# A vision tower's second attention divides its probabilities on GpSimd, with four smaller edits ahead of it

### What is the reference?

```
h = patches(x) @ W + b + pos_emb
h = h + attention(layernorm(h))                  # layer 0, 12 heads

xn = layernorm(h)                                # layer 0: slots, 4 experts x 256 slots
logits   = einsum('bnd,esd->bnes', xn, phi)
dispatch = softmax(logits, axis=1)               # over the 16 tokens of an image
combine  = softmax(logits over e,s together)
slots = einsum('bnd,bnes->besd', xn, dispatch)
y = gelu(slots @ w1 + b1) @ w2 + b2
h = h + einsum('besd,bnes->bnd', y, combine)

xn = layernorm(h)                                # layer 1: low-rank attention, 6 heads of 32
q, k, v = xn @ qA @ qB, xn @ kA @ kB, xn @ vA @ vB
q, k = rotary(q), rotary(k)
att = softmax(causal(q @ k.T / sqrt(32)), axis=-1)
h = h + (att @ v) @ o_w

h = h + routed_experts(layernorm(h))             # layer 1: 2 of 4 groups, 2 of 8 experts in each
```

### Which lines change?

Five edits:

1. Slot weights: GpSimd makes the fourth add too (2 to 1), and DVE takes only the reciprocal. The last tile is no longer on GpSimd: DVE sums its 16 values by one reduction, takes the reciprocal and multiplies.
2. Loads: the eight loads for the second attention are issued by SP at the start of the hidden pieces.
3. Last transposes: those of tile 6 go behind the last projections and the low-rank matmuls, on PE, and their emptying behind the low-rank emptying, on ACT.
4. Semaphores: the ended ones are cleared at the start of the hidden pieces, without a barrier of its own; six that live longer are taken outside the scope.
5. Second attention: DVE takes the reciprocal only (`inverse`), and GpSimd multiplies.

```diff
--- before.py
+++ after.py
@@ -80,11 +80,9 @@
         return sem
 
     @staticmethod
-    def retire(nc):
-
-        nc.clear_and_free_semaphores(Scope.ended)
-        nc.all_engine_barrier()
-        Scope.ended = []
+    def retire(nc, ended):
+
+        nc.clear_and_free_semaphores(ended)
 
     def block(self):
         return self.enter_context(self.nc.Block())
@@ -563,6 +561,13 @@
                 sp.dma_start(qT[KD:KM, b, :], a["mask_q"]).then_inc(mask_in, 16)
             sp.dma_start(kTm[KD:KM], a["mask_k"].unsqueeze(1).to_broadcast([MASKS, HEADS_U, TOKENS])).then_inc(mask_in, 16)
 
+        @block.gpsimd
+        def _(pool):
+            for u in range(TILES):
+                pool.wait_ge(rinv_ready, u + 1)
+                pool.tensor_tensor(prob[:, u % 2], prob[:, u % 2], rinv[:, u % 2, :].unsqueeze(2).to_broadcast([P, HEADS_U, P]),
+                                   ALU.mult).then_inc(prob_ready, 1)
+
         @block.tensor
         def _(pe):
             w.to_low(pe, g, 1, sc[0][:, 0], low_ready)
@@ -716,12 +721,11 @@
                 dve.wait_ge(max_raw, u + 1)
                 dve.tensor_scalar(nmax[:, b, :], nmax[:, b, :], SCALE, None, ALU.mult).then_inc(max_ready, 1)
 
-            def normalize(u):
+            def inverse(u):
                 dve.wait_ge(exp_done, HEADS_U * (u + 1))
+                if u >= 2:
+                    dve.wait_ge(prob_ready, u - 1)
                 dve.reciprocal(rinv[:, u % 2, :], rsum[:, u % 2, :]).then_inc(rinv_ready, 1)
-                dve.wait_ge(rinv_ready, u + 1)
-                dve.tensor_tensor(prob[:, u % 2], prob[:, u % 2], rinv[:, u % 2, :].unsqueeze(2).to_broadcast([P, HEADS_U, P]),
-                                  ALU.mult).then_inc(prob_ready, 1)
 
             def leave_transposed(u):
                 dve.wait_ge(pt_ready, u + 1)
@@ -736,7 +740,7 @@
             maximum(0)
             maximum(1)
             for u in range(TILES):
-                normalize(u)
+                inverse(u)
                 if u + 2 < TILES:
                     maximum(u + 2)
                 leave_transposed(u)
@@ -759,7 +763,7 @@
         dl = s.ps("dl", [P, 2, 512])
         tp = s.ps("tp", [P, 2, 512])
         part = s.sb("part", [P, 2, SLOT_CHUNKS, TILE_IMAGES, 8])
-        half_done, quarter_done, eighth_done = (s.sem(n) for n in ("half_done", "quarter_done", "eighth_done"))
+        half_done, quarter_done, eighth_done, sum_done = (s.sem(n) for n in ("half_done", "quarter_done", "eighth_done", "sum_done"))
         step, cl_ready, lg_ready, cmax_ready, cexp_ready, rz_ready, tp_ready, ct_done, dl_ready, dsub_ready, dexp_ready, \
             dsum_ready, dn_done = (
             s.sem(n) for n in ("step", "cl_ready", "lg_ready", "cmax_ready", "cexp_ready", "rz_ready", "tp_ready",
@@ -847,11 +851,10 @@
             c = Chain(dve, step)
 
             def inverse(i):
-                dve.wait_ge(eighth_done, i + 1)
+                dve.wait_ge(sum_done, i + 1)
                 if i >= 2:
                     dve.wait_ge(dn_done, i - 1)
-                c.after(dve.tensor_tensor(dsum[:, i % 2], part[:, i % 2, :, :, 0], part[:, i % 2, :, :, 1], ALU.add))
-                dve.reciprocal(dsum[:, i % 2], dsum[:, i % 2]).then_inc(dsum_ready, 1)
+                dve.reciprocal(dsum[:, i % 2], part[:, i % 2, :, :, 0]).then_inc(dsum_ready, 1)
 
             def maximum(i):
                 dve.wait_ge(lg_ready, i + 1)
@@ -871,8 +874,15 @@
                     inverse(i - 2)
                 if i + 1 < TILES:
                     maximum(i + 1)
-            for i in range(TILES - 2, TILES):
-                inverse(i)
+            inverse(TILES - 2)
+            last = TILES - 1
+            each, total = by_image(tile(Dn, last)), dsum[:, last % 2]
+            dve.wait_ge(dexp_ready, last + 1)
+            dve.wait_ge(dn_done, last - 1)
+            c.after(dve.tensor_reduce(total, each, AX.X, ALU.add))
+            dve.reciprocal(total, total).then_inc(dsum_ready, 1)
+            dve.wait_ge(dsum_ready, last + 1)
+            c.after(dve.tensor_tensor(each, each, spread(total), ALU.mult))
             dve.wait_ge(rz_ready, TILES)
             c.after(dve.tensor_tensor(zn[:], ze[:], rz[:].unsqueeze(2).to_broadcast([P, TILES, SLOT_E]), ALU.mult))
 
@@ -888,17 +898,19 @@
                 pool.tensor_tensor(sums[:, :, :, 0:4], sums[:, :, :, 0:4], sums[:, :, :, 4:8], ALU.add).then_inc(quarter_done, 1)
                 pool.wait_ge(quarter_done, i + 1)
                 pool.tensor_tensor(sums[:, :, :, 0:2], sums[:, :, :, 0:2], sums[:, :, :, 2:4], ALU.add).then_inc(eighth_done, 1)
+                pool.wait_ge(eighth_done, i + 1)
+                pool.tensor_tensor(sums[:, :, :, 0], sums[:, :, :, 0], sums[:, :, :, 1], ALU.add).then_inc(sum_done, 1)
 
             def normalize(i):
                 pool.wait_ge(dsum_ready, i + 1)
                 pool.tensor_tensor(by_image(tile(Dn, i)), by_image(tile(Dn, i)), spread(dsum[:, i % 2]), ALU.mult).then_inc(dn_done, 1)
 
-            for i in range(TILES):
+            for i in range(TILES - 1):
                 add_up(i)
                 if i >= 1:
                     normalize(i - 1)
-            normalize(TILES - 1)
-            pool.wait_ge(dn_done, TILES)
+            normalize(TILES - 2)
+            pool.wait_ge(dn_done, TILES - 1)
 
 
 def load_image(sp, pieces, n, G, dT, arrived):
@@ -913,19 +925,21 @@
         sp.dma_start(G[rows, :], each).then_inc(arrived, 16)
 
 
-def hidden_pieces(nc, g, Dn, b1, b2_rows, pieces, b_dram, rest):
+def hidden_pieces(nc, g, Dn, b1, b2_rows, pieces, b_dram, w):
 
     WIDE = SLOT_E * HID
     ALL = WIDE + ALL_SLOTS
+    ended, Scope.ended = Scope.ended, []
     with Scope(nc, "hid") as s:
         gp = s.sb("gp", [P, 2, 3, ALL], BF16)
-        rest = rest[:].rearrange("p c d -> p (c d)").rearrange("p (n c) -> p n c", n=3)
+        rest = w.turned[:].rearrange("p c d -> p (c d)").rearrange("p (n c) -> p n c", n=3)
         b1f = s.sb("b1f", [P, 2, WIDE // P])
         bp = s.sb("bp", [P, 3, WIDE // P], BF16)
         gps = [s.ps(f"gps{i}", [P, 2, 512]) for i in range(4)]
         b_in, step, g_ready, one, rest1, two, three_dve, three_pool, b_done, g_out = (
             s.sem(n) for n in ("b_in", "step", "g_ready", "one", "rest1", "two", "three_dve", "three_pool", "b_done", "g_out"))
         out_done = g.g_out
+        Scope.retire(nc, ended)
         block = s.block()
         STEPS = SLOT_E + 1
         steps = [(i, e) for i in range(TILES) for e in range(STEPS)]
@@ -951,6 +965,8 @@
         @block.sync
         def _(sp):
             sp.dma_start(b1f[:, 0, :], b1).then_inc(b_in, 16)
+            for dst, src in w.loads:
+                sp.dma_start(dst, src).then_inc(w.w_in, 16)
             sp.wait_ge(b_done, 1)
             sp.dma_start(b_dram.rearrange("k (p c) -> p k c", p=P), bp[:]).then_inc(g_out, 16)
 
@@ -1105,9 +1121,6 @@
                 sp.dma_start(G[i][PROWS:BROWS, :], b_dram).then_inc(more_rows, 16)
 
             def image(n, m, r, first):
-                if m == FIRST_TURN // 2:
-                    for dst, src in w.loads:
-                        sp.dma_start(dst, src).then_inc(w.w_in, 16)
                 if first and m < 2:
                     return
                 if not (first and m < 4):
@@ -1211,12 +1224,13 @@
 
             for grp in range(2):
                 mix(IMAGES - 1, 1, grp, None, False, None)
-            for i in range(TILES - 1):
+            for i in range(TILES - 2):
                 turn_rows(i)
             down((TILES - 1) % 2, IMAGES // 2, range(BLOCKS))
             pe.wait_ge(xnT_done, NKD * 2)
             w.to_low(pe, g, 0, hp[2][:, 1], low_ready)
             w.to_low_v(pe, g, 0, hp[0][:, 0], low_ready)
+            turn_rows(TILES - 2)
             turn_rows(TILES - 1)
 
         @block.scalar
@@ -1242,11 +1256,11 @@
 
             for i in range(0, TILES - 2, 2):
                 leave_turned(i, 2)
-            leave_turned(TILES - 2, 1)
             act.wait_ge(low_ready, 1)
             w.leave_low(act, 0, hp[2][:, 1], low_done)
             act.wait_ge(low_ready, 2)
             w.leave_low_v(act, 0, hp[0][:, 0], low_done)
+            leave_turned(TILES - 2, 1)
             leave_turned(TILES - 1, 1)
 
         @block.vector
@@ -1871,8 +1885,8 @@
             g.b2 = kept.sb("b2", [P, SLOT_E, D])
             g.G = [kept.sb(f"G{i}", [BROWS, SLOT_E * HID], BF16) for i in range(2)]
             g.dT = [kept.sb(f"dT{i}", [BROWS, ALL_SLOTS], BF16) for i in range(2)]
-            g.rows_in, g.ones = kept.sem("rows_in"), kept.sem("ones")
-            g.image_in = [kept.sem(f"image_in{i}") for i in range(4)]
+            g.rows_in, g.ones = nc.alloc_semaphore("rows_in"), nc.alloc_semaphore("ones")
+            g.image_in = [nc.alloc_semaphore(f"image_in{i}") for i in range(4)]
             second = Attention1(nc, kept, g, a)
             with Scope(nc, "pre") as pre:
                 g.w1 = pre.sb("w1", [P, SLOT_E, HID + HALF])
```

(3 more changed lines are left out.)

### What does the profiler show before the change?

One profiled execution on the slowest core, in us unless ns is written; L12 is line 12 of the kernel. 1 busy time (PEld: TensorE's weight loads), 2 busy tenths in 40 slices (PEclk: granted clock), 3 DMA queues, 4 the chain that ended last, 5 costly groups with the idle time before them and its releaser, 6 DMA issues. The chain is left out here.

```text
span 1097.2 us, 20300 instructions
## 1 busy us (share of the span) xinstructions
PE 980.2 (89%) x7536; PEld 647.9 (59%) x7536; DVE 392.3 (36%) x1047; ACT 666.2 (61%) x1226; POOL 299.3 (27%) x351
## 2 busy tenths in 40 slices
PE   8878759778999999999999999885269999999997
PEld 8345435342344444444444445654159999999996
DVE  2556958561011211321212121475732222222233
ACT  0475838578888888888888885482123334443332
POOL 0111753231133320000000000000465665565531
PEclk9898969899999999999999999698569999999999
DMA  9000008989755555555555530105479999999985
GB/s 347 25 1 1 1 10 318 315 332 183 145 120 127 120 116 117 123 124 120 121 120 116 116 87 2 30 1 171 150 237 321 326 322 326 331 323 327 321 255 130
DMA packets 76350, 185.90 MB, mean 169 GB/s; under 512 B 15784, under 2 KB 34632, under 8 KB 75992
## 3 DMA queue, kind: packets, MB, share of 16 engines
q1 hardware_dynamic: 64012, 169.95, 52.3%
q0 software_dynamic: 11808, 14.39, 6.4%
q10 hardware_dynamic: 432, 0.26, 0.1%
HBM read 148.87 MB, written 35.69 MB: 168 GB/s over the span
## 5 line engine op out<-in xcount | busy, mean ns | idle before, releaser
L1230 ACT ACTIVATE sle_H<-sle_hp 128x1024 f32<-128x1024 f32 x384 | 367.4, 1024 | 58.5 <-PE sle_hp L1153 58.4
L1718 ACT ACTIVATE ext_H<-ext_hp,ext_bias 128x128 f32<-128x128 f32 x378 | 104.1, 398 | 162.5 <-issue 159.0
L1170 PE MATMUL sle_up<-sle_H,sle_cw 128*32 128x512 f32 (+1 forms) x2048 | 192.4, 494 | 0.0
L1660 PE MATMUL ext_yp<-rmoe_w,ext_H 128*128 128x192 f32 x756 | 133.5, 326 | 1.1 <-issue 0.6
L1262 DVE STREAM_TRANSPOSE sle_UT<-sle_up 128x256 f32<-128x256 f32 x64 | 37.3, 583 | 269.4 <-PE sle_up L1170 269.4
L1816 POOL DMA_INDIRECT sum<-ext_y,ext_yi x61 | 97.1, 1591 | 94.7 <-DVE ext_gate L1740 49.6
L1660 PEld LDWEIGHTS ext_yp<-rmoe_w,ext_H 128*128 128x128 f32 x756 | 121.5, 190 | 1.5 <-issue 1.5
L1133 POOL COPY sle_cw<-keep_CT 128x128 f32<-128x128 f32 x64 | 18.6, 292 | 359.5 <-PE sle_up L1170 359.5
L1153 PE MATMUL sle_hp<-keep_G,keep_dT 99*128 99x512 bf16 (+1 forms) x512 | 102.5, 334 | 11.1 <-PEq L920 6.8
L1170 PEld LDWEIGHTS sle_up<-sle_H,sle_cw 128*32 128x32 f32 x2048 | 53.6, 109 | 87.1 <-issue 73.6
L1153 PE MATMUL sle_hp<-sle_G,sle_dT 99*128 99x512 bf16 (+1 forms) x512 | 99.9, 327 | 1.2 <-ACT sle_H L1230 1.1
(11 more groups left out here) (275 smaller groups left out, 1203.0 us busy)
## 6 DMA issues: line engine op xcount, KB each, us to landing
rmoe_w<-W SPq DMA_DIRECT2D x126, 576.0 KB, 5.8
pieces<-hid_gp SPq DMA_DIRECT2D x16, 1152.0 KB, 4.9
keep_G<-pieces SPq DMA_DIRECT2D x32, 288.0 KB, 4.1
sle_G<-pieces SPq DMA_DIRECT2D x32, 288.0 KB, 4.0
pieces<-hid_gp SPq DMA_DIRECT2D x8, 768.0 KB, 5.6
keep_G<-pieces SPq DMA_DIRECT2D x32, 192.0 KB, 4.1
sle_G<-pieces SPq DMA_DIRECT2D x32, 192.0 KB, 4.0
keep_CT<-xT SPq DMA_DIRECT2D x6, 512.0 KB, 6.7
```

The source lines that it names most:

```text
L1170: mm = pe.matmul(to[32 * e:32 * e + 32], cw[:, p, 2 * e + grp, :], H[:, p, h:h + width], start=(p == 0 and grp == 0), stop=(p == 1 and grp ...
L1230: act.activation(H[:, p, WIDTH * k:WIDTH * (k + 1)], hp[k % DEEP][:].rearrange("p a c -> p (a c)"), ACT.Gelu_apprx_tanh).then_inc(gelu_don ...
L1660: mm = pe.matmul(yp[:, 0:D], H[:, q, c, :], rt.w2[:, w, c, :], start=(c == 0), stop=(c == HC - 1))
L1718: act.activation(H[:, q, c, :], hp[q][:, c % 2, (c // 2) * P:(c // 2 + 1) * P], ACT.Gelu, bias=bias[:, q, c:c + 1]).then_inc(gelu_done, 1)
```

### How fast was the old version?

| | us |
|---|---|
| median of three runs | 1096.89 |
| lowest and highest run | 1092.27, 1098.7 |
| profiled execution | 1098.95 |
| its span in the trace | 1097.2 |

### Faster or slower?

New time over old: 0.9903, so faster.

The changed kernel's median over 20 runs is 1087.46 us (1076.97 to 1093.21), against 1094.88 for the kernel before in 20 runs of its own. The ratio is 0.9903 with a 95% interval of 0.9876 to 0.9930, so it is faster, by some 10.6 us by the ratio. The ratio is of fast runs alone, the medians are of all. The forecast was 1084 in 1076 to 1092, faster. Its profiled execution has a span of 1088.1 us, against 1097.2.

The account below looks back on a forecast made before the run. It read the kernel as stages ending one after the other behind a gather of all engines. From 1098.95 us, -7.0 - 4.8 - 2.6 - 1.5 - 3.0 + 3.7 = -15.2 gave 1083.7, said as 1084, range 1076 to 1092.

Parts of the forecast that it names:

- Slot weights, -7.0: Slot weights' end: GpSimd makes the fourth add, DVE alone does the last tile; gain 7.0 us, 5.5 to 7.5.
- Loads, -4.8: Experts at image 4: PE's wait and the slower matmuls behind it go; gain 4.8 us, 3.2 to 5.0.
- Last transposes, -2.6: Experts' end: projections no longer wait for tile 6's normalization and transposes; gain 2.6 us, 2.2 to 2.65.
- Semaphores, -1.5: Boundary before the second attention: the clear and a further barrier leave its 1.95 us; gain 1.5 us.
- Clock, -3.0: Second attention's start: less idle time ahead keeps PE's clock from halving; gain 3.0 us, floor 0.
- the clock falls all the same: Second attention's start: remaining idle time still lowers the clock, the 3.0 us gain is missing; 1087 us, chance 0.20.
- The ceiling: Second attention's start: most that a full clock could gain, 5.1 us, from 1.85 in low-rank groups and 3.2 after.
- Division, +3.7: Second attention's tile loop: GpSimd's multiplication at 1.6 us replaces DVE's 0.957; cost 3.7 us, 2.5 to 5.2.
- GpSimd kept waiting by DVE: Second attention: DVE lengthens each GpSimd multiplication by 1.1 to 1.9 us; 1095 us, chance 0.12.
- The slower side: Second attention's tile loop: PE's waits bring its clock to 0.50, loop 20 us longer; 1106 us, chance 0.05.
- Loads only moving their wait: Image 4: the pieces' own DMA queue is late, so the 4.8 us stays; 1088.5 us, chance 0.15.
- three signs of being wrong: Multiplications nearer 2.5 than 1.6 us; 0.50 clock still behind the boundary; an unnamed stage changing by over 1 us.

Follow-up runs that it names:

- e5: Kernel before with the slot weights' edit alone: that stage 53.23 us (59.49 before), the part ahead of the second attention 14.92 us, 0.35 more than before.
- e6: Kernel before with the eight loads alone moved to the hidden pieces: experts 423.27 us (428.47 before), no wait of PE at image 4.
- e7: Kernel before with the order of the last transposes alone: 1.35 us to the projections (4.14 before), then 14.56 us to the second attention.
- e2: Kernel before with the division alone moved to GpSimd: ratio 0.9984 to the kernel before (0.9950 to 1.0018), second attention 58.48 us.
- e4: Changed kernel with eight filler matmuls on PE ahead of tile 7's transposes: ratio 0.9841 to the kernel before, second attention 51.81 us.
- e1: Changed kernel with the division back on DVE: ratio 0.9878 to the kernel before (0.9836 to 0.9919), second attention 56.93 us.
- e3: Changed kernel with the division's multiplication split, three heads on GpSimd and three on DVE: ratio 0.9887 to the kernel before, second attention 58.10 us.

### Why was the prediction right, and where it failed?

*Slot weights, -7.0: -6.2, right* within its bounds (-5.5 to -7.5). The add was taken at 0.25 and measured 0.31, and GpSimd's pitch came out at 4.77 for 4.75. What sets the start of DVE's tail was read half right. The prediction took it from the last exponentials, at 4.75 a tile; they came sooner, at 4.33 a tile ((143.39 - 113.1) / 7, from GpSimd's first add), and did not matter. The condition it named beside that, GpSimd being through with tile 5 by 142.5, is the one that decides: 146.64 is 142.9 less the 3.76 that came in ahead. The edit has a price elsewhere that nobody foresaw, the 0.35 of e5.

*Loads, -4.8: -5.1* in the pair, and e6 shows it alone. *Last transposes, -2.6: -2.8.* The edit also takes away a wait behind which the projections ran at a lower clock in three executions of six; that was not foreseen. *Semaphores, -1.5: -1.3* in the pair; PE's wait fell by 1.69, and the part holds 0.35 of it back. These are the slot weights' 0.35 and not the two transposes that now stand there: e7 has the transposes and 14.56, e5 has 14.92 without them.

*Clock, -3.0: this step failed.* "If the clock then holds" did not come true: nothing was gained. Halving the idle time was not enough; the first rival, "the clock falls all the same", is what happened. In the pair the stage even lost 0.95 ahead of the scores, since the fall comes with the stage's first matmul; e2, whose boundary is that of before, shows the same 19.86, so this is the scatter of the place where the clock falls, and no cost of the change. The ceiling was nearly right. Against the kernel before, e4 gains 1.75 up to the queries and keys (1.85 forecast) and 3.6 from there to the scores (13.72 to 10.09; 3.2 forecast), 5.4 for 5.1. DVE, which the prediction took as the bound there, is busy for 4.00 of 4 in e4's 688 to 692.

*Division, +3.7: right in its mechanism, over in its size.* The loop's formula with 1.47 in place of 1.6 gives 3.06 - 0.96 + 1.47 + 0.05 = 3.62, and 3.62 is what the pitches measure. That PE's work covered the loop in the middle tiles is so: in the kernel before it has no idle time there,

```profile
728.00:732.00 4.00, 4.00 (x33) 2.99 (x31) 3.42 (x7) 3.57 (x20) 0.00 (x0) 1.00 0.00 0
```

and waits 1.53 a tile in the changed kernel's last ones. The price is 2.6 to 3.1 by e2 and 2.1 to 2.6 by e1, without and with the first multiplication's 0.51, so at the small end of the bounds (2.5 to 5.2) or just under it. The nearest row was not the one of equal size but the one of equal kind, the broadcast multiplication scaled down (1.45). The figure of 1.96 times VectorE's time from the Trainium skill's GPSIMD Engine Reference (section 3.1), which is of an addition, does not hold for this instruction: 1.470 / 0.957 = 1.54.

*The time.* With the clock's term at zero the sum is -12.2, some 1087 on the profiled execution of before, where the rival stood. The measured parts make -11.4. That the median, 1087.46, meets that figure so closely is luck in part: the execution that the sum starts from lies 4 us above the median of the kernel before (1098.95 and 1094.88), and the measured gain is 10.6.

*The rivals.* GpSimd kept waiting by DVE: no, since nothing with two SBUF operands was left on DVE; e3 put one there and got it. The slower side, a fall in the tile loop: no, the changed kernel's windows from 704 to the loop's end are at 1.00. (Its price uses 19 where its own working gives 20; nothing hangs on it.) Loads only moving their wait: no, by e6.

*Its own signs.* Of the three signs of being wrong, two came. The window behind the boundary still shows 0.50, which is the failed step. Stages that were not named changed by more than 1 us: ahead of the slot weights +3.76, routing +1.49, tiles -2.44. Their code is the same, and among the thirteen kernels they differ by 8.35, 5.06 and 2.80, so this sign could not tell a wrong prediction from a right one.

### What carries over to other kernels?

Price an operation that moves between engines by the latency loop it stands in, and by the row of the same kind: 0.26 of GpSimd's extra 0.5 us showed in a tile's pitch where PE's work had covered the loop (3.62 for 3.36), and all of it where nothing had (3.62 for 3.07), although GpSimd had nothing else to do and DVE had time to spare. Where a stage starts at half clock, do not count on the clock's gain because some idle time ahead of it goes: here half of it went and nothing was gained. Test it with fillers, as e4 does. Look also at what a removed wait does to the work behind it, not only at the wait.

### What was not expected of the hardware?

Two idle pieces, 0.97 and 0.78 us with 0.43 of matmuls between them, were followed by some 20 us at half clock, which cost 6 us, and eight fillers in the first one alone kept full clock up to the scores, three executions of three. The shorter boundary did not do it without the fillers (four of four), nor the fillers without the shorter boundary (one).

Code that is the same in all these kernels, ahead of the slot weights, took 89.65 to 98.00 us, most of it by the granted clock: 0.98 over that stretch in e5 against 0.88 in the changed kernel's:

```profile
0.00:89.60 89.60, 70.02 (x612) 51.49 (x612) 45.65 (x133) 38.82 (x75) 11.23 (x23) 0.98 0.31 115
```

```profile
0.00:97.20 97.20, 77.87 (x612) 56.60 (x613) 45.74 (x133) 38.79 (x75) 11.25 (x23) 0.88 0.28 106
```

That is most of the whole change, so one time of one execution says little here, and the parts have to be read from the rows. Why the clock falls in that stretch in some executions and not in others stays open. In the slot weights, a third part of `dsum` would let DVE start its tail without tile 5; as GpSimd itself ends at 148.42, an estimate from the rows above is 1.3 us at most. It was not tried.
